# Attention in a macaron block: value products of two key blocks in one visit

## The chip, the cores and the metric

The kernel runs on one core of one Trainium2 chip. The metric is the device time of one execution in microseconds; below, us always means that. Where a time is quoted for a part of the kernel, it comes from one profiled execution.

## What is computed

A block of three residual stages over x of shape (4, 2048, 256), all in float32:

```python
x = x + 0.5 * ffn(layernorm(x))
x = x + attn(layernorm(x))
x = x + 0.5 * ffn(layernorm(x))

def attn(x):                       # 16 heads of 16, N = 2048, rotary q and k
    q, k, v = heads(x @ qkv_w.T + qkv_b)
    p = softmax((rotate(q) @ rotate(k).T) * 16 ** -0.5)
    return merge(p @ v) @ proj_w.T + proj_b

def ffn(x):                        # with x_prev, the token before
    r = sigmoid(mix(x, x_prev, mu_r) @ W_r.T)
    return r * (relu(mix(x, x_prev, mu_k) @ W_k.T) ** 2 @ W_v.T)
```

## The kernel before, in words

There are three stages. Stage 1 is the first ffn and the projection to q, k and v; stage 2 is the attention, 64 heads (16 heads of 4 batch entries) one after the other; stage 3 is the second ffn. Each engine has its own program, and engines wait for each other by semaphores that count finished instructions. TensorE executes its program strictly in the order written, so the order of calls in its program is the schedule.

A head has 16 steps, one for each block of 128 keys. In step `s` of head `n` TensorE computes the scores of that key block against all 2048 queries as four units of 512 queries (`score_unit`, L1010), which go to two PSUM banks in turn (`s_ps`). ScalarE takes each unit as it comes and writes its exponential into `probs` (L582); unit `j` may be computed only when the exponential of the unit two before has read the bank. `add_values` (L1019) multiplies the probabilities of a key block with the values: four products, one for each 512 queries, each 32 columns wide and each to its own 32 partitions of one PSUM bank (`o_ps`), where the 16 blocks of a head are added up. They are float32 and appear in the trace as two records each. The scores are bfloat16 products of operands that are split into three parts and stacked, which makes them exact enough.

Before the exponential a shift is needed, the maximum over the keys of each query. It is found from a second set of score products that run one to two heads ahead: `max_unit` (L891) computes 512 keys for 128 queries, four such units in each step, and VectorE reduces each pair of units to a maximum (L676). These use four other PSUM banks, so two pairs; a unit that begins a pair waits until the pair two before has been reduced. Head 63, and the second half of head 62, have no maxima left to find.

The order of a step in TensorE's program is: score units 0 and 1; the value products of the block before; score unit 2; one maxima unit; score unit 3; three maxima units; in some steps a small transpose or projection. The value products wait for the exponentials of their block (`exps`), and count up `pv` when they are done. ScalarE waits on `pv` before it overwrites the half of `probs` that two blocks share in turn; VectorE's `take_output` (L777) waits on it for the last block of a head, transposes `o_ps` and releases it (`o_read`); SP waits on it before it loads the slot of a finished head anew (`load_head`). Four heads make one round of a hardware loop on every engine.

`probs` lies in SBUF where stage 1 has other buffers; the q and k slots, and what is declared behind them, lie over buffers that only the first stage uses (`rot`, `split` and others).

Of the kernel before, what the change touches and what calls it, by code (L numbers as in the profile page):

```python
# [22 lines left out]
ACT = mybir.ActivationFunctionType  # L23
AX = mybir.AxisListType

P = 128
BATCH, SEQ, DIM = 4, 2048, 256
# [8 lines left out]
CHUNKS = TOKENS // CHUNK  # L36
# [5 lines left out]
KB = SEQ // P  # L42
QC = SEQ // 512
PAIRS = KB * 2
UNITS = KB * QC
HEADCOUNT = HEADS * BATCH
VCOLS = 32
EPS = 1e-5
SCALE = float(HD) ** -0.5
HALF_UNITS = UNITS // 2  # L50
# [3 lines left out]
def max_units(n, step):  # L54

    todo = [(1, u) for u in range(HALF_UNITS, UNITS)] + [(2, u) for u in range(HALF_UNITS)]
    if isinstance(n, int):
        todo = [t if n + t[0] < HEADCOUNT else None for t in todo]
    per = len(todo) // KB
    return [t for t in todo[per * step:per * step + per] if t]  # L60
# [17 lines left out]
def shift_step(n):  # L78

    return max_done(n) + 3  # L80


def macaron(nc, x, wqkv_t, bqk, bv2, wp_t, pb, wr_t, wk_t, wv_t, mu, cos, sin, ident, out):
# [8 lines left out]
    with ctx:  # L92
        def sb(name, shape, dt=F32, to=ctx):
            return to.enter_context(nc.sbuf_tensor(name, shape, dt))

        def sem(name):
            return ctx.enter_context(nc.semaphore(name))
# [27 lines left out]
        kact = sb("kact", [P, KO, CHUNK], F32, ffn_only)  # L125
        gate = sb("gate", [P, CT, DIM], F32, ffn_only)
        ffn_only.close()
        probs = sb("probs", [P, 2, QC, 512])

        vsl = sb("vsl", [P, BATCH, KB, VCOLS])  # L130
        ones = sb("ones", [P // 2, SHIFT * SEQ // (P // 2)], BF16)
# [21 lines left out]
        for b in range(1, BATCH):  # L153
            q_slot.append(sb(f"q_slot{b}", [P, SEQ], BF16))
            k_slot.append(sb(f"k_slot{b}", [P, SEQ], BF16))
        oT = sb("oT", [P, HD, VCOLS])
        rowsum = sb("rowsum", [P, HD])
        attn = sb("attn", [P, DIM])
        attnT = sb("attnT", [P, KO, P])

# [4 lines left out]
        m_ps, s_ps, o_ps = ps[:, 0:4, :], ps[:, 4:6, :], ps[:, 6, :]  # L165
# [45 lines left out]
        rot_s = sem("rot_s")  # L211
        part = [sem(f"part{n}") for n in range(PARTS)]
# [20 lines left out]
        pv = sem("pv")  # L233
# [21 lines left out]
        def at(i, j):  # L255

            return BCHUNKS * i + j, i + j // BCHUNKS, j % BCHUNKS
# [15 lines left out]
        def has(i, j, d):  # L273
            return inner(i, j) or 0 <= BCHUNKS * i + j + d < CHUNKS
# [4 lines left out]
        def head_steps(eng, step):  # L279

            step(0, 0, 0)
            with eng.Fori(0, HEADS - 1) as i:
                for k in range(1, 1 + BATCH):
                    step(BATCH * i + k, k % BATCH, i + k // BATCH)
            for k in range(1, BATCH):
                step(HEADCOUNT - BATCH + k, k, HEADS - 1)

        def known(n, v):
            return isinstance(n, int) and n == v

        def own_banks(n, s):

            return known(n, HEADCOUNT - 1) or (known(n, HEADCOUNT - 2) and s > max_done(n) + 1)

        def score_bank(n, s, j):
            return m_ps[:, j, :] if own_banks(n, s) and j >= 2 else s_ps[:, j % 2, :]
# [100 lines left out]
        def _(pool):  # L397
            nc.gpsimd.memset(eps[:, :], EPS).then_inc(const, 1)
            nc.gpsimd.memset(minus_half[:, :], -0.5).then_inc(const, 1)
# [74 lines left out]
        def _(act):  # L474
# [7 lines left out]
            def evacuate_T(f, i, j):  # L482

                c, b, q = at(i, j)
                for ko in range(KO):
                    act.wait_ge(f.tps, 2 * c + 1 + ko)
                    if has(i, j, -2):
                        act.wait_ge(f.mix, c)
                    nc.scalar.activation(xnT[:, q % 2, ko, 1:], t_ps[:, ko, :], ACT.Copy).then_inc(f.xnT, 1)
# [71 lines left out]
            def copy_shift(n):  # L561
                act.wait_ge(cps, n + 1)
                if not known(n, 0):
                    act.wait_ge(shift_ld, 16 * SHIFT * n)
                nc.scalar.activation(shiftT[:, :], c_ps[0:SHIFT * KB, :], ACT.Copy).then_inc(shiftT_s, 1)

            def copy_attn(n):
                act.wait_ge(aT_s, n + 1)
                nc.scalar.activation(attnT[:, :, :].rearrange("p k t -> p (k t)"),
                                     aT_ps.rearrange("p k t -> p (k t)"), ACT.Copy).then_inc(attnT_s, 1)  # L570
# [3 lines left out]
            def head(n, b, h):  # L574
                for s in range(KB):
                    if known(n, HEADCOUNT - 1) and s == OPEN_STEP:
                        evacuate_T(f2, 0, 0)
                    for j in range(QC):
                        act.wait_ge(sps, UNITS * n + QC * s + j + 1)
                        if j == 0 and not (known(n, 0) and s < 2):  # L580
                            act.wait_ge(pv, KB * n + s - 1)
                        nc.scalar.activation(probs[:, s % 2, j, :], score_bank(n, s, j), ACT.Exp,  # L582
                                             scale=SCALE).then_inc(exps, 1)
                    if s == ATTN_STEP and not known(n, 0):
                        copy_attn(n - 1)
                    if not known(n, HEADCOUNT - 1) and s == shift_step(n):
                        copy_shift(n + 1)
# [265 lines left out]
        def _(pe):  # L853
            def transpose_chunk(to, src, s_xn, s_tps, c):
                pe.wait_ge(s_xn, c + 1)
                for ko in range(KO):
                    for t in range(CT):
                        last = nc.tensor.transpose(to[:, ko, t * P:(t + 1) * P], src[:, t, ko * P:(ko + 1) * P], idf[:, :])  # L858
                    last.then_inc(s_tps, 1)
# [142 lines left out]
            def score_unit(n, b, s, j):  # L1002

                if own_banks(n, s) and j == 2 and not own_banks(n, s - 1):
                    pe.wait_ge(mxd, PAIRS * HEADCOUNT)
                if own_banks(n, s) and own_banks(n, s - 1):
                    pe.wait_ge(exps, UNITS * n + QC * (s - 1) + j + 1)
                elif not (known(n, 0) and s == 0 and j < 2):
                    pe.wait_ge(exps, UNITS * n + QC * s + j - 1)
                nc.tensor.matmul(score_bank(n, s, j), k_slot[b][0:FULL, s * P:(s + 1) * P],  # L1010
                                 q_slot[b][0:FULL, j * 512:(j + 1) * 512], start=True, stop=True).then_inc(sps, 1)

            def add_values(n, b, s):

                if s == 0 and not known(n, 0):
                    pe.wait_ge(o_read, n)
                for j in range(QC):
                    pe.wait_ge(exps, UNITS * n + QC * s + j + 1)
                    last = nc.tensor.matmul(o_ps[VCOLS * j:VCOLS * (j + 1), :], vsl[:, b, s, :], probs[:, s % 2, j, :],  # L1019
                                            start=s == 0, stop=s == KB - 1)  # L1020
                last.then_inc(pv, 1)

# [24 lines left out]
            def head(n, b, h):  # L1047
                if known(n, 0):
                    pe.wait_ge(ones_ld, 16)
                pe.wait_ge(shift_ld, 16 * SHIFT * (n + 1))  # L1050
                for s in range(KB):
                    if known(n, 0) and s == KB - 1:
                        pe.wait_ge(ones_ld, 16 * BATCH)
                    if known(n, HEADCOUNT - 1) and s == OPEN_STEP - 1:
                        transpose_chunk(t_ps, xn, f2.xn, f2.tps, 0)
                    score_unit(n, b, s, 0)
                    score_unit(n, b, s, 1)

                    if s:
                        add_values(n, b, s - 1)  # L1060
                    elif not known(n, 0):
                        add_values(n - 1, (b - 1) % BATCH, KB - 1)
                    score_unit(n, b, s, 2)
                    units = max_units(n, s)
                    for ahead, u in units[:1]:
                        max_unit(landed(n + ahead, h + (b + ahead) // BATCH), (b + ahead) % BATCH, u)
                    score_unit(n, b, s, 3)
                    for ahead, u in units[1:]:
                        max_unit(landed(n + ahead, h + (b + ahead) // BATCH), (b + ahead) % BATCH, u)
                    if s == ATTN_STEP and not known(n, 0):  # L1070
                        transpose_attn(n - 1)
                    if s == PROJECT_STEP and not known(n, 0):
                        project(n - 1)
                    if not known(n, HEADCOUNT - 1) and s == shift_step(n):
                        transpose_shift(n + 1)

            head_steps(pe, head)
            add_values(HEADCOUNT - 1, BATCH - 1, KB - 1)

            def step3(i, j):  # L1080
# [56 lines left out]
```

## Time and profile before

| | us |
|---|---|
| median of 3 runs | 3883.56 (3883.43 to 3883.62) |
| span of the profiled execution | 3875.7 |
| TensorE busy | 3670.7 (95%) |
| VectorE busy | 3122.6 (81%) |
| ScalarE busy | 2521.1 (65%) |
| stretch of the heads with maxima, start to end | about 593 to 3620 |

The span is from the first to the last instruction; the time of a run is measured around it. Busy is the union of an engine's instructions. Matmuls overlap each other in the trace: a product of 512 columns is recorded with some 380 ns while the next one starts some 216 ns after it, so for TensorE the starts tell more than the durations. In the rows, PE is TensorE, PEld its weight loads, DVE VectorE, ACT ScalarE, POOL GpSimd, SP SyncE; names such as `probs<-ps` are output and input.

### The profile page before, as it was taken

What the parts mean: (1) busy time and instruction counts of PE and PEld (TensorE: products, weight loads), DVE (VectorE), ACT (ScalarE), POOL (GpSimd) and SP (SyncE); (2) the same over time, 40 slices, a digit from 0 to 9 for tenths busy, and PEclk for the clock granted to TensorE, in tenths of its full rate; (3) what the DMA queues carried; (4) which work ended last, traced back from release to release, by engine and by line L of the source; (5) the groups of instructions that cost most, each with busy time, mean ns of one, the idle gap of its engine ahead of it and who ended that gap; (6) DMA issues with size and microseconds to landing.
All of it is one profiled execution on the core that took longest, in us unless ns stands there. A gap on an engine that the chain in (4) does not pass through costs nothing.

```text
span 3875.7 us, 63411 instructions
## 1 busy us (share of the span) xinstructions
PE 3670.7 (95%) x19008; PEld 1343.9 (35%) x19008; DVE 3122.6 (81%) x3617; ACT 2521.1 (65%) x4610; POOL 351.3 (9%) x265
## 2 busy tenths in 40 slices
PE   7777769999999999999999999999999999999999
PEld 4544432323232323232323232323232323233277
DVE  7888888878787888787878787878787878788477
ACT  3333326777777777777777777777777777777733
POOL 3555543000000000000000000000000000000000
PEclk9888879999999999999999999999999999999999
DMA  4111211000000000000000000000000000000011
GB/s 160 66 65 65 69 62 42 20 21 20 21 20 21 20 21 20 21 20 21 20 21 20 21 20 21 20 21 20 21 20 21 20 21 20 21 20 11 1 38 49
DMA packets 203820, 118.67 MB, mean 31 GB/s; under 512 B 140088, under 2 KB 190520, under 8 KB 203192
## 3 DMA queue, kind: packets, MB, share of 16 engines
q1 hardware_dynamic: 202344, 113.18, 10.1%
q8 instruction: 195, 3.19, 0.3%
q14 instruction: 177, 1.45, 0.1%
q10 hardware_dynamic: 1104, 0.85, 0.1%
HBM read 71.50 MB, written 41.94 MB: 29 GB/s over the span
## 4 chain that ended last, share of the span: by engine, by line
PE 89%; DVE 6%; issue 4%; POOL 1%; ACT 0%; DVEq 0%; ACTq 0%; POOLq 0%
PE ps L1010 27%; PE ps L1019 27%; PE ps L891 22%; PE ps L865 5%; PE ps L948 3%; PE ps L915 2%; PE ps L1033 1%; DVE xres L666 1%; DVE mx L676 1%; PE ps L858 1%; DVE xn L627 1%; DVE gate L663 1%; DVE bn L615 1%; DVE vout L717 0%; POOL rstd L411 0%
## 5 line engine op out<-in xcount | busy, mean ns | idle before, releaser
L676 DVE TENSOR_REDUCE mx<-ps 128x1 f32<-128x1024 f32 x2048 | 2412.6, 1219 | 527.7 <-PE ps L891 527.4
L582 ACT ACTIVATE probs<-ps 128x512 f32<-128x512 f32 x4096 | 2222.5, 595 | 822.4 <-PE ps L1010 819.2
L1010 PE MATMUL ps<-q_slot,k_slot 98*128 98x512 bf16 x4096 | 1436.7, 386 | 44.6 <-issue 43.7
L891 PE MATMUL ps<-k_slot,q_slot 96*128 96x512 bf16 x4096 | 1240.1, 384 | 24.2 <-DVE mx L676 19.2
L1019 PE MATMUL ps<-probs,vsl 128*32 128x512 f32 x8192 | 1113.3, 610 | 0.0
L1010 PEld LDWEIGHTS ps<-q_slot,k_slot 98*128 98x128 bf16 x4096 | 389.3, 97 | 1449.5 <-ACT probs L582 1154.8
L891 PEld LDWEIGHTS ps<-k_slot,q_slot 96*128 96x128 bf16 x4096 | 398.8, 98 | 423.3 <-DVE mx L676 46.5
L409 POOL TENSOR_TENSOR veps<-mv,eps 128x4 f32<-128x4 f32 x48 | 9.7, 201 | 3316.9 <-DVE mv L620 3316.9
L1019 PEld LDWEIGHTS ps<-probs,vsl 128*32 128x32 f32 x8192 | 166.3, 108 | 285.8 <-issue 275.8
L858 PE MATMUL ps<-idf,xn 128*128 128x128 f32 x384 | 64.4, 323 | 117.4 <-DVE xn L627 117.4
L627 DVE TENSOR_SCALAR xn<-xres,mv,rstd 128x256 f32 (+1 forms) x192 | 123.5, 705 | 24.8 <-POOL rstd L411 24.8
L948 PE MATMUL ps<-x2T,w_qkv 128*128 128x512 f32 x256 | 137.7, 687 | 0.3 <-ACT x2T L526 0.3
L915 PE MATMUL ps<-xk,w_k 128*128 128x512 f32 x256 | 117.7, 603 | 5.1 <-DVE xr_even L651 5.1
L865 PE MATMUL ps<-w_v,kact 128*128 128x256 f32 x512 | 117.9, 383 | 3.3 <-DVE xres L792 3.3
L497 ACT ACTIVATE relu<-ps 128x512 f32<-128x512 f32 x64 | 38.3, 599 | 126.8 <-PE ps L915 126.8
L777 DVE STREAM_TRANSPOSE oT<-ps 128x512 f32<-128x512 f32 x64 | 45.4, 709 | 81.9 <-PE ps L1019 70.3
L427 POOL TENSOR_TENSOR prod<-qkpre,sin_t 128x512 f32<-128x512 f32 x64 | 102.3, 1622 | 87.1 <-ACT qkpre L533 87.1
L533 ACT ACTIVATE qkpre<-ps,b_qk 128x512 f32<-128x512 f32 x64 | 44.0, 687 | 97.7 <-PE ps L948 97.6
L865 PEld LDWEIGHTS ps<-w_v,kact 128*128 128x128 f32 x512 | 98.4, 192 | 17.8 <-DVE xres L792 3.7
L858 PEld LDWEIGHTS ps<-idf,xn 128*128 128x128 f32 x384 | 54.7, 167 | 140.4 <-DVE xn L627 114.7
L541 ACT ACTIVATE split<-rot 128x2048 bf16<-128x2048 f32 x16 | 30.6, 1911 | 105.5 <-DVE rot L707 105.5
L666 DVE SCALAR_TENSOR_TENSOR xres<-gate,xres 128x512 f32 (+1 forms) x64 | 90.7, 1418 | 5.2 <-DVE gate L663 3.9
(59 smaller groups left out, 1546.2 us busy)
## 6 DMA issues: line engine op xcount, KB each, us to landing
qk_scr<-split SPq DMA_DIRECT2D x64, 384.0 KB, 3.5
k_slot<-qk_scr SPq DMA_DIRECT2D x384, 64.0 KB
q_slot<-qk_scr SPq DMA_DIRECT2D x64, 192.0 KB
v_scr<-vout SPq DMA_DIRECT2D x16, 512.0 KB, 2.9
q_slot<-qk_scr SPq DMA_DIRECT2D x64, 128.0 KB
vsl<-v_scr SPq DMA_DIRECT2D x64, 128.0 KB
out<-xres SPq DMA_DIRECT2D x16, 512.0 KB, 2.9
xres<-x SPq DMA_DIRECT2D x3, 2048.0 KB, 8.2
```

The source lines that it names most:

```text
L427: last = nc.gpsimd.tensor_tensor(prod[:, a, half, :], qkpre[:, a, 1 - half, :], sin_t[:, span], ALU.mult)
L582: nc.scalar.activation(probs[:, s % 2, j, :], score_bank(n, s, j), ACT.Exp, scale=SCALE).then_inc(exps, 1)
L627: last = nc.vector.tensor_scalar(to[:, t, :], xres[:, bass.ds(CT * c + t, 1), :].rearrange("p a d -> p (a d)"), mv[:, w, t, 0:1], rstd[:, ...
L666: nc.vector.scalar_tensor_tensor(out=xs, in0=g, scalar=0.25, in1=xs, op0=ALU.mult, op1=ALU.add).then_inc(f.out, 1)
L676: nc.vector.tensor_reduce(mx[:, b % 2, pair // 2, pair % 2:pair % 2 + 1], m_ps[:, k:k + 2, :].rearrange("p a n -> p (a n)"), AX.X, ALU.max ...
L858: last = nc.tensor.transpose(to[:, ko, t * P:(t + 1) * P], src[:, t, ko * P:(ko + 1) * P], idf[:, :])
L865: last = nc.tensor.matmul(to[:, t // 2, (t % 2) * DIM:(t % 2 + 1) * DIM], lhsT[:, ko, t * P:(t + 1) * P], w[:, ko, cols], start=ko == 0, s ...
L891: last = nc.tensor.matmul(m_ps[:, kc % 2 if early else kc, :], q_slot[b][0:STACK, qb * P:(qb + 1) * P], k_slot[b][0:STACK, kc * 512:(kc + ...
L915: last = nc.tensor.matmul(k_ps[:, mo, :], w_k[:, ko, mo * P:(mo + 1) * P], xk[:, par, ko, :], start=ko == 0, stop=ko == KO - 1)
L948: last = nc.tensor.matmul(k_ps[:, u % 2, :], w_qkv[:, ko, u * P:(u + 1) * P], x2T[:, ko, :], start=ko == 0, stop=ko == KO - 1)
L1010: nc.tensor.matmul(score_bank(n, s, j), k_slot[b][0:FULL, s * P:(s + 1) * P], q_slot[b][0:FULL, j * 512:(j + 1) * 512], start=True, stop=T ...
L1019: last = nc.tensor.matmul(o_ps[VCOLS * j:VCOLS * (j + 1), :], vsl[:, b, s, :], probs[:, s % 2, j, :], start=s == 0, stop=s == KB - 1)
```

## The change

TensorE's program no longer adds the values of one block in each step. In every second step (even `s`) it adds those of the two blocks before, one after the other in the place where one stood; in odd steps it goes from score unit 1 straight to score unit 2. In step 0 of a head these are the last two blocks of the head before, and after the last head the last two are added at the end. All other calls keep their places.

For that the probabilities of four blocks are held instead of two: a second tile, `probs_odd`, is declared behind the q and k slots, and blocks go to the two tiles in pairs. ScalarE's wait on `pv` is for the block four before instead of two before. As `probs_odd` lies over buffers of stage 1, ScalarE waits once, in step 2 of head 0, for the last uses of `rot` and `split`.

```diff
+PROBS = 4
-        probs = sb("probs", [P, 2, QC, 512])
+        probs = [sb("probs_even", [P, 2, QC, 512])]
...
+        probs.append(sb("probs_odd", [P, 2, QC, 512]))
...
                 for s in range(KB):
...
+                    if known(n, 0) and s == 2:
+                        act.wait_ge(part[2], CHUNKS)
+                        act.wait_ge(rot_s, CHUNKS)
                     for j in range(QC):
                         act.wait_ge(sps, UNITS * n + QC * s + j + 1)
-                        if j == 0 and not (known(n, 0) and s < 2):
-                            act.wait_ge(pv, KB * n + s - 1)
-                        nc.scalar.activation(probs[:, s % 2, j, :], score_bank(n, s, j), ACT.Exp,
+                        if j == 0 and not (known(n, 0) and s < PROBS):
+                            act.wait_ge(pv, KB * n + s - PROBS + 1)
+                        nc.scalar.activation(probs[s // 2 % 2][:, s % 2, j, :], score_bank(n, s, j), ACT.Exp,
                                              scale=SCALE).then_inc(exps, 1)
...
-                    last = nc.tensor.matmul(o_ps[VCOLS * j:VCOLS * (j + 1), :], vsl[:, b, s, :], probs[:, s % 2, j, :],
+                    last = nc.tensor.matmul(o_ps[VCOLS * j:VCOLS * (j + 1), :], vsl[:, b, s, :], probs[s // 2 % 2][:, s % 2, j, :],
...
-                    if s:
+                    if s and s % 2 == 0:
+                        add_values(n, b, s - 2)
                         add_values(n, b, s - 1)
-                    elif not known(n, 0):
+                    elif s == 0 and not known(n, 0):
+                        add_values(n - 1, (b - 1) % BATCH, KB - 2)
                         add_values(n - 1, (b - 1) % BATCH, KB - 1)
...
             head_steps(pe, head)
+            add_values(HEADCOUNT - 1, BATCH - 1, KB - 2)
             add_values(HEADCOUNT - 1, BATCH - 1, KB - 1)
```

## Rows read from the trace of the kernel before

**Rows 1.** The page, parts 1, 4 and 5: busy time, the chain, the costliest groups.
```profile
PE 3670.7 (95%) x19008; PEld 1343.9 (35%) x19008; DVE 3122.6 (81%) x3617; ACT 2521.1 (65%) x4610; POOL 351.3 (9%) x265
...
PE ps L1010 27%; PE ps L1019 27%; PE ps L891 22%; PE ps L865 5%; PE ps L948 3%; PE ps L915 2%; PE ps L1033 1%; DVE xres L666 1%; DVE mx L676 1%; PE ps L858 1%; DVE xn L627 1%; DVE gate L663 1%; DVE bn L615 1%; DVE vout L717 0%; POOL rstd L411 0%
...
L676 DVE TENSOR_REDUCE mx<-ps 128x1 f32<-128x1024 f32 x2048 | 2412.6, 1219 | 527.7 <-PE ps L891 527.4
L582 ACT ACTIVATE probs<-ps 128x512 f32<-128x512 f32 x4096 | 2222.5, 595 | 822.4 <-PE ps L1010 819.2
```

**Rows 2.** Busy time by stage: stretch, length, PE, PEld, DVE, ACT, POOL, clock, DMA.
```profile
643.00:3597.00 2954.00, 2910.05 (x16032) 896.98 (x16031) 2403.52 (x2378) 2152.78 (x4024) 0.00 (x0) 0.99 0.08 20
```

**Rows 3.** Timeline, 1985 to 1992: start, duration, instruction, count, idle before and releaser.
```profile
1985.31 0.64 PE L1010 MATMUL ps<-q_slot,k_slot 98*128 98x512 bf16 x2
1985.56 0.10 PEld L1010 LDWEIGHTS ps<-q_slot,k_slot 98*128 98x128 bf16 x1 [0.37 <-ACT probs L582]
1985.81 1.09 ACT L582 ACTIVATE probs<-ps 128x512 f32<-128x512 f32 x2 [0.30 <-PE ps L1010]
...
1985.88 1.06 PE L1019 MATMUL ps<-probs,vsl 128*32 128x512 f32 x8
...
1986.88 0.39 PE L1010 MATMUL ps<-q_slot,k_slot 98*128 98x512 bf16 x1
...
1987.31 1.08 ACT L582 ACTIVATE probs<-ps 128x512 f32<-128x512 f32 x2 [0.41 <-PE ps L1010]
1987.33 0.38 PE L1010 MATMUL ps<-q_slot,k_slot 98*128 98x512 bf16 x1
...
1987.55 0.81 PE L891 MATMUL ps<-k_slot,q_slot 96*128 96x512 bf16 x3
1987.96 2.36 DVE L676 TENSOR_REDUCE mx<-ps 128x1 f32<-128x1024 f32 x2 [0.53 <-PE ps L891]
...
1988.20 0.64 PE L1010 MATMUL ps<-q_slot,k_slot 98*128 98x512 bf16 x2
1988.44 0.10 PEld L1010 LDWEIGHTS ps<-q_slot,k_slot 98*128 98x128 bf16 x1 [0.37 <-ACT probs L582]
...
1991.08 0.64 PE L1010 MATMUL ps<-q_slot,k_slot 98*128 98x512 bf16 x2
```

**Rows 4.** Timeline, 689.2 to 690.3, cut so that one visit's halves stand apart.
```profile
689.16 0.64 PE L1019 MATMUL ps<-probs,vsl 128*32 128x512 f32 x4
...
689.61 0.61 PE L1019 MATMUL ps<-probs,vsl 128*32 128x512 f32 x4
```

**Rows 5.** Timeline, 574 to 594: maxima alone, until head 0 begins at 593.
```profile
575.67 18.83 DVE L676 TENSOR_REDUCE mx<-ps 128x1 f32<-128x1024 f32 x16 [1.34 <-PE ps L891]
...
576.95 2.17 PE L891 MATMUL ps<-k_slot,q_slot 96*128 96x512 bf16 x4 [0.47 <-DVE mx L676]
...
590.83 2.79 SPq L323 DMA_DIRECT2D qk_scr<-split  x4
```

**Rows 6.** Timeline, 1997 to 2001: one loop end and the visit after it.
```profile
1997.64 0.60 PE L1010 MATMUL ps<-q_slot,k_slot 98*128 98x512 bf16 x2 [3.51 <-issue]
...
1998.17 1.93 PE L1019 MATMUL ps<-probs,vsl 128*32 128x512 f32 x8
...
2000.17 0.72 DVE L777 STREAM_TRANSPOSE oT<-ps 128x512 f32<-128x512 f32 x1 [4.08 <-PE ps L1019]
```

**Rows 7.** Timeline, 3645 to 3650: a step of the last head.
```profile
3646.15 1.04 PE L1010 MATMUL ps<-q_slot,k_slot 98*128 98x512 bf16 x4
...
3648.69 1.04 PE L1010 MATMUL ps<-q_slot,k_slot 98*128 98x512 bf16 x4
```

**Rows 8.** Busy time and granted clock of three stretches; columns as in the second group.
```profile
300.00:400.00 100.00, 77.07 (x273) 50.63 (x273) 86.30 (x149) 36.35 (x50) 55.61 (x31) 0.86 0.20 69
1998.20:2001.40 3.20, 3.20 (x13) 0.71 (x13) 0.72 (x1) 1.63 (x3) 0.00 (x0) 0.50 0.03 8
...
3641.00:3680.00 39.00, 38.90 (x195) 11.81 (x194) 12.09 (x38) 32.21 (x64) 2.43 (x4) 1.00 0.00 1
```

## The prediction

> **What bounds the kernel now.** I read the page first [rows 1]. TensorE is busy for 95% of the span, and its score products (L1010), value products (L1019) and maxima products (L891) carry 27, 27 and 22% of the chain that ended last. VectorE's reductions (L676) and ScalarE's exponentials (L582) idle mostly because they wait for TensorE. Next, the stretch of the heads as a whole [rows 2]: 2910 of 2954 us TensorE-busy, so this is the stage to argue about, and it is 76% of the time. Then one plain step in order of time [rows 3]. I write S0 to S3 for the four score products of a step, V for the visit of four value products, M0 to M3 for the maxima products, and exp0 to exp3 for the exponentials. TensorE's order is S0 S1 V S2 M0 S3 M1 M2 M3. From S0 to the S0 two steps on is 1991.08 - 1985.31 = 5.77 us, 2.885 us a step. TensorE stands still in it for next to nothing: S1 starts 0.25 us after S0, where other neighbours are 0.22 apart, because S1 reuses the bank that exp3 has just read. So the step is TensorE's own time, but ScalarE is only 0.03 us behind. That is the number to watch: V is the time in which exp0 and exp1 run, and the change takes V out of every second step.
>
> **The pieces, from the rows.** All in us.
> - S1 to V 0.32 (1985.56 to 1985.88), V to S2 1.00, S2 to M1 0.67, S2 to the next S0 1.32, M1 to the next S0 0.65, S3 to the next S0 0.87 [rows 3].
> - Inside V, the second four records start 0.45 after the first four (689.16 to 689.61) [rows 4]. Each value product is two records, so one block is 2 x 0.45 = 0.90 of streaming. Around it, entry costs 0.32 - 0.22 = 0.10 and exit 1.00 - 0.90 = 0.10.
> - S0 to the start of exp0 is 0.50, S2 to exp2 0.43; two exponentials back to back take 1.08 [rows 3], and one takes 0.60 [rows 1]. A score product that waits for its bank starts 0.05 after the exponential ends (1987.31 + 1.08 = 1988.39, load at 1988.44) [rows 3].
> - M1 to the first reduction is 0.41 (1987.55 to 1987.96), and two reductions take 2.36 [rows 3]. How soon a maxima product follows the reduction that frees its banks can't be seen in a plain step, since none waits there. It is seen ahead of the heads, where nothing but maxima runs: the first reduction starts at 575.67 and lasts 1.22 [rows 1], the product that needs its banks starts at 576.95, so 0.06 later [rows 5].
>
> **The even step, with two blocks of value products.** No wait remains on S1, so S0 to V is 0.22 + 0.32 = 0.54. V to S2 becomes 1.00 + 0.90 = 1.90 if the second block joins the first as the two passes of one block join. The step is 0.54 + 1.90 + 1.32 = 3.76, with M1 at 0.54 + 1.90 + 0.67 = 3.11. The trace of before shows no two visits in a row: at the low end the join costs nothing beyond the passes (below that nothing, as no row shows passes closer than 0.45), at the high end a whole entry and exit, 0.20. I take the low end, as the second pass of a visit already changes the weights of all four column strips, and that is the nearest row.
>
> The Trainium skill, "TensorEngine Tiling (Array Packing)", section Key Properties, says that changing the tiling mode drains the engine; the 0.20 around each visit agrees with it, and by it alone the change would save one drain per pair (the first rival).
>
> **The odd step, without value products.** Two chains run here, and both are longer than TensorE's own 8 x 0.22 = 1.73.
> - ScalarE. S0 at 0, exp0 from 0.50, exp1 ends at 0.50 + 1.08 = 1.58, S3 at 1.63 (it reuses exp1's bank), next S0 at 1.63 + 0.87 = 2.50. S2 likewise starts only at 0.50 + 0.60 + 0.05 = 1.15, where it now has 0.22 after S1 to come. V used to cover just this.
> - VectorE. There are banks for two pairs of maxima. M2 of the odd step needs the second reduction of the even step, which has been fed late, behind the long visit: M1 of the even step 3.11, + 0.41, + 2.36, + 0.06 = 5.94, and the next S0 is M2 to S0 later, 0.65 - 0.22 = 0.43, at 6.37. The odd step is thus 6.37 - 3.76 = 2.61.
> VectorE's chain ends last, by 0.11. The other engines then have slack: in the even step TensorE is alone for 1.90 and both queues run dry.
>
> A pair of steps: 6.37 against 5.77, so +0.60. Heads 0 to 61 and the first half of head 62 have maxima: 62 x 16 + 8 = 1000 steps, 500 pairs: +300 us.
>
> **What else moves.**
> - ScalarE's wait for the value products is loosened to four blocks back, done at least a step earlier; it stays as a wait that holds nobody. The two waits added at step 2 of head 0 are for stage 1: the store that itself waits for the last part leaves at 590.83, ahead of head 0 [rows 5]. Zero.
> - VectorE's transpose of the output waits for the last block, now the second of the visit in step 0; behind it stand that step's reductions. The visit ends at 0.54 + 1.06 + 0.90 = 2.50; the transpose follows a visit by 0.07 and takes 0.72 (at 2000.17) [rows 6], so it ends at 3.29, before the first reduction can start at 3.11 + 0.41 = 3.52. Zero; without that cover up to 0.9 a head.
> - SP's loads of a later head wait for the same count and go out 0.9 later; behind them stands the store of the shift, which goes only in step 10, and the head just loaded is first read by maxima products more than a whole head later (two heads ahead of the running one, in its second half). Zero.
> - TensorE's small products after M3 (step 10) lie in an even step, and the odd step's margin of 0.11 absorbs part: up to 62 x 0.11 = 7 us back; taken as -5.
> - At the loop ends (every fourth head) TensorE stands for 3.5, and the visit after it takes 1.93 in place of 1.06 [rows 6]: the granted clock there is 0.50, that is 1.2 GHz [rows 8]. The second block of that visit now falls partly there too (at most +0.9), and products behind it no longer do. Fifteen ends: taken as +3.
> - The last one and a half heads have no maxima. There a step is 2.54 (3648.69 - 3646.15), longer than TensorE's own 4 x 0.22 + 1.10 = 1.98 [rows 7], so ScalarE holds it; with a double visit it stops once in two steps and not twice. The gain is at most twelve pairs x 2 x (2.54 - 1.98) = 13 us; taken as -4.
>
> Sum: +300 - 5 + 3 - 4 = +294. The profiled execution's span is 3875.7 us and the median of the runs 3883.6, 7.9 more, around the span; the sum goes on the span (4169.7) and the same 7.9 on top: **4177.6 us**.
>
> **Rivals.**
> - The change does what its order suggests and the waits are hidden: a pair keeps TensorE's time and loses one entry and exit, 5.77 - 0.20 - 0.06 (both waits of S1) = 5.51, so -0.26 x 500 = -130, **3754 us**, faster. Its place is S2 of the odd step; it decides there: exp0 would have to be done when S2 comes, 0.44 after S0, and the rows give 1.15. For it: TensorE is 95% busy and its visits carry 0.20 each. 3%.
> - The odd step is held by throughput alone, the two reductions' 2.36, as exponentials and reductions queue up over the long visit: 3.76 + 2.36 = 6.12, +0.35 x 500 = +175, less 6: **4053 us**. Against it: there are two score banks and two pairs of maxima banks, so nothing can be queued. 4%. The Trainium skill, "TensorEngine Tiling (Array Packing)", section PSUM Bottleneck, warns that tiling speeds up TensorE and not the emptying of PSUM; no run here shows yet by how much that holds this kernel.
> - VectorE's wait is not there and ScalarE's chain holds the odd step: 3.76 + 2.50 = 6.26, +0.49 x 500 = 245 - 6: **4123 us**. 9%.
> - The join of the two visits costs a whole entry and exit: +0.20 a pair, **4278 us**. 8%.
> - The granted clock falls. In the pair TensorE idles from S1's end (0.22 + 0.39) to S2 (1.15), 0.54 of 6.37. For it: at 300 to 400 us, TensorE is 77% busy and the mean clock 0.86. Against it: in the last head, whose steps wait for ScalarE as well [rows 7], it is 1.00 [rows 8]. A pair at 1.2 GHz would have a visit and products twice as long, some 3.5 us more; one pair in ten is thus 175 us, **4350 us** and more. 5%.
> - It all balances, within 0.2%: an odd step of 5.77 - 3.76 = 2.01, shorter than either chain and than the reductions themselves. 2%.
>
> **How the numbers follow.** My forecast has 69%, and is the likeliest. The range reaches from ScalarE's chain alone (4123, a little below for the roundings of 0.01 in terms that count 500 times) to the full join (4278): 4112 to 4285, which holds 69 + 9 + 8 = 86%. A difference under 0.2% is about what a measurement of this kernel can't tell from no change. Faster 3%, within 0.2% 2%, slower 95%.
>
> **What would show it.** In the changed trace: two visits in a row with S2 1.90 after V; even steps of 3.76 and odd ones of 2.61; in the odd steps S2 released by an exponential and M2 by a reduction; TensorE's busy share down and the reductions' total unchanged; longer idle of VectorE and ScalarE in the even step. An odd step of 2.50 with M2 never waiting would show VectorE's chain wrong; S2 2.10 after V the join; odd steps near 1.73 the whole argument.

## The result, and the profile after

| | before | after |
|---|---|---|
| median, us | 3883.49 | 4165.42 |
| span of the profiled execution, us | 3875.7 | 4164.0 |
| TensorE busy | 95% | 89% |

The changed kernel is slower: 1.0731 times the time before (95% interval 1.0716 to 1.0747), 282 us by the medians, 288 us from span to span. The forecast was 4177.6 us, the range 4112 to 4285.

The page of the changed kernel, parts 1, 4 and 5, against [rows 1]. Two lines of the page before stand ahead of it, from parts 4 and 5:

```profile
PE 89%; DVE 6%; issue 4%; POOL 1%; ACT 0%; DVEq 0%; ACTq 0%; POOLq 0%
...
L1010 PE MATMUL ps<-q_slot,k_slot 98*128 98x512 bf16 x4096 | 1436.7, 386 | 44.6 <-issue 43.7
```

```profile
PE 3700.8 (89%) x19008; PEld 1349.5 (32%) x19008; DVE 3127.1 (75%) x3617; ACT 2515.4 (60%) x4610; POOL 350.6 (8%) x265
...
PE 80%; ACT 8%; DVE 6%; issue 5%; POOL 1%; ACTq 0%; DVEq 0%; POOLq 0%
...
L681 DVE TENSOR_REDUCE mx<-ps 128x1 f32<-128x1024 f32 x2048 | 2413.2, 1220 | 763.2 <-PE ps L896 753.4
L1015 PE MATMUL ps<-q_slot,k_slot 98*128 98x512 bf16 x4096 | 1431.0, 387 | 301.7 <-ACT probs_even L587 126.5
```

The work is the same: VectorE 3127.1 us busy against 3122.6, and the reductions take as long as before. What has grown is waiting. ScalarE has come into the chain that ended last with 8%, and the score products stand still for 302 us where they stood 45 us before, which were the loop ends. VectorE keeps its 6% of the chain, although the forecast has it end last in the odd step; the rows below show why the chain passes it by. The stretch of the heads, 643 to 3880, tells who waits for whom (the view of waits: total us, times, longest), and its TensorE-busy time against [rows 2]:

```profile
PEld ps L896 <- DVE mx L681: 200.3, 488, 0.5
PE ps L1015 <- ACT probs_even L587: 123.0, 244, 0.6
PE ps L1015 <- ACT probs_odd L587: 120.8, 244, 0.6
```

```profile
643.00:3880.00 3237.00, 2944.38 (x16039) 903.95 (x16040) 2408.42 (x2379) 2150.02 (x4026) 0.00 (x0) 0.99 0.07 18
```

There are two of these waits in each pair of steps (the stretch holds 488 pairs), 488 times each: a score product waits for ScalarE, 243.8 / 488 = 0.50 us each, and a maxima product for VectorE. Idle TensorE in the stretch: 3237 - 2944 = 293 us, against 2954 - 2910 = 44 before.

One pair of steps of the changed kernel in order of time (L1015 are scores, L1024 values, L896 maxima), which answers to [rows 3]:

```profile
1799.53 0.60 PE L1015 MATMUL ps<-q_slot,k_slot 98*128 98x512 bf16 x2
...
1800.06 1.92 PE L1024 MATMUL ps<-probs_odd,vsl 128*32 128x512 f32 x16
1800.51 0.13 PEld L1024 LDWEIGHTS ps<-probs_odd,vsl 128*32 128x32 f32 x4 [0.30 <-issue]
1800.94 0.13 PEld L1024 LDWEIGHTS ps<-probs_odd,vsl 128*32 128x32 f32 x4 [0.30 <-issue]
...
1801.92 0.39 PE L1015 MATMUL ps<-q_slot,k_slot 98*128 98x512 bf16 x1
...
1802.58 0.81 PE L896 MATMUL ps<-k_slot,q_slot 96*128 96x512 bf16 x3
1803.00 2.36 DVE L681 TENSOR_REDUCE mx<-ps 128x1 f32<-128x1024 f32 x2 [1.34 <-PE ps L896]
...
1803.23 0.64 PE L1015 MATMUL ps<-q_slot,k_slot 98*128 98x512 bf16 x2
...
1803.73 2.16 ACT L587 ACTIVATE probs_even<-ps 128x512 f32<-128x512 f32 x4 [0.30 <-PE ps L1015]
...
1804.38 0.39 PE L1015 MATMUL ps<-q_slot,k_slot 98*128 98x512 bf16 x1 [0.51 <-ACT probs_even L587]
...
1804.87 0.39 PE L1015 MATMUL ps<-q_slot,k_slot 98*128 98x512 bf16 x1
...
1805.09 0.92 PE L896 MATMUL ps<-k_slot,q_slot 96*128 96x512 bf16 x3
1805.41 0.11 PEld L896 LDWEIGHTS ps<-k_slot,q_slot 96*128 96x128 bf16 x2 [0.43 <-DVE mx L681]
...
1805.85 0.60 PE L1015 MATMUL ps<-q_slot,k_slot 98*128 98x512 bf16 x2
```

The even step, 1799.53 to 1803.23, takes 3.70 us, with two visits in a row and S2 1.86 after their start. The odd step, 1803.23 to 1805.85, takes 2.62. In it S2 starts 1.15 after S0, S3 at 1.64, both behind exponentials, and M2 comes only when the second reduction of the even step is over (1803.00 + 2.36 = 1805.36, its weights load at 1805.41). Ahead of that, VectorE had been idle for 1.34, as nothing reached it during the visits. M2's wait shows as idle time of the weight loads alone: the record of M1, from 1805.09 on and some 0.38 long as all of them, is not over when M2 begins, so TensorE counts as busy, and the chain does not turn to VectorE. A pair: 6.32 against 5.77.

### The profile page after: what moved, and what is told of

Read it like the earlier page. It is cut to its first block, busy times and chain, and to the rows that moved or that the text cites. A ratio compares the mean times of both kernels' runs of the same rounds, so it can differ in the third digit from the quotient of the medians.

```text
span 4164.0 us, 63470 instructions
## 1 busy us (share of the span) xinstructions
PE 3700.8 (89%) x19008; PEld 1349.5 (32%) x19008; DVE 3127.1 (75%) x3617; ACT 2515.4 (60%) x4610; POOL 350.6 (8%) x265
## 4 chain that ended last, share of the span: by engine, by line
PE 80%; ACT 8%; DVE 6%; issue 5%; POOL 1%; ACTq 0%; DVEq 0%; POOLq 0%
PE ps L1024 23%; PE ps L1015 23%; PE ps L896 22%; PE ps L870 4%; ACT probs_odd L587 4%; ACT probs_even L587 4%; PE ps L953 3%; PE ps L920 1%; PE ps L1038 1%; DVE xres L671 1%; DVE mx L681 1%; PE ps L863 1%; DVE xn L632 1%; DVE gate L668 1%; DVE bn L620 0%
## 5 line engine op out<-in xcount | busy, mean ns | idle before, releaser
L1015 PE MATMUL ps<-q_slot,k_slot 98*128 98x512 bf16 x4096 | 1431.0, 387 | 301.7 <-ACT probs_even L587 126.5
L587 ACT ACTIVATE probs_even<-ps 128x512 f32<-128x512 f32 x2048 | 1109.8, 595 | 562.6 <-PE ps L1015 562.5
L587 ACT ACTIVATE probs_odd<-ps 128x512 f32<-128x512 f32 x2048 | 1108.8, 595 | 538.1 <-PE ps L1015 534.8
L896 PE MATMUL ps<-k_slot,q_slot 96*128 96x512 bf16 x4096 | 1289.9, 384 | 25.3 <-DVE mx L681 19.0
L1015 PEld LDWEIGHTS ps<-q_slot,k_slot 98*128 98x128 bf16 x4096 | 389.0, 97 | 1491.3 <-ACT probs_odd L587 620.7
L1024 PE MATMUL ps<-probs_odd,vsl 128*32 128x512 f32 x4096 | 513.9, 620 | 0.0
L896 PEld LDWEIGHTS ps<-k_slot,q_slot 96*128 96x128 bf16 x4096 | 361.8, 98 | 449.9 <-DVE mx L681 251.5
L1024 PE MATMUL ps<-probs_even,vsl 128*32 128x512 f32 x4096 | 494.2, 600 | 0.0
L1024 PEld LDWEIGHTS ps<-probs_odd,vsl 128*32 128x32 f32 x4096 | 110.1, 111 | 253.4 <-issue 241.5
L1024 PEld LDWEIGHTS ps<-probs_even,vsl 128*32 128x32 f32 x4096 | 107.3, 109 | 247.3 <-issue 243.0
```

Of the source, the lines that this page charges most:

```text
L587: nc.scalar.activation(probs[s // 2 % 2][:, s % 2, j, :], score_bank(n, s, j), ACT.Exp, scale=SCALE).then_inc(exps, 1)
L896: last = nc.tensor.matmul(m_ps[:, kc % 2 if early else kc, :], q_slot[b][0:STACK, qb * P:(qb + 1) * P], k_slot[b][0:STACK, kc * 512:(kc + ...
```

## Experiments

In all of them the theory is the forecast's: the odd step is held by two chains of delays side by side, VectorE's through the two pairs of maxima banks (2.62) and, just under it, ScalarE's through the two score banks (2.50). Rivals: amounts of work, one chain alone, the second tile of probabilities, or the double visit as such. Step lengths below are from S0 to S0 in the traces, in a loop round without a loop end.

**One cut at each chain, then both.** The edits in the changed kernel:

```diff
 # half of each reduction
-                                        m_ps[:, k:k + 2, :].rearrange("p a n -> p (a n)"), AX.X, ALU.max).then_inc(mxd, 1)
+                                        m_ps[:, k, :], AX.X, ALU.max).then_inc(mxd, 1)
 # half of each exponential, from head 1 on
+                        w = 512 if known(n, 0) else 256
-                        nc.scalar.activation(probs[s // 2 % 2][:, s % 2, j, :], score_bank(n, s, j), ACT.Exp,
+                        nc.scalar.activation(probs[s // 2 % 2][:, s % 2, j, 0:w], score_bank(n, s, j)[:, 0:w], ACT.Exp,
```

> The changed kernel, but each reduction reads one of its pair's two banks (512 of 1024 columns), so half of each maximum is left out; all products stay. Theory: the odd step is 2.62 us because its third maxima product waits for the second reduction of the even step; with that wait gone the scores' chain through the two banks and ScalarE holds it at 2.50. Pair 6.32 - 0.12 = 6.20, 500 pairs: 4165 - 60 = 4105 us (within 12). Rival, the amount of VectorE's work holds the odd step: with reductions of some 0.6 us each, ScalarE's amount of 4 x 0.49 = 1.98 would be next, 4165 - 0.64 x 500 = 3845 us. Rival, VectorE has no part in it: 4165 us.

> The changed kernel, but from head 1 on each exponential covers 256 of its 512 columns, so half of the probabilities is left out (stale); reductions and products stay. Theory: the reductions' chain holds the odd step at 2.62 whatever ScalarE does, so the heads with maxima keep their time and only the last one and a half heads, which ScalarE holds, gain some 10 us: 4155 us (within 12). Rival, ScalarE alone holds the odd step: S2 0.95 after S0, S3 at 1.27, next S0 at 2.13, so 4165 - 0.49 x 500 = 3920 us.

> The changed kernel with both cuts: half of each maximum and, from head 1 on, half of the probabilities left out. Theory: two chains stand side by side in the odd step, so together the cuts bring much more than the 60 + 10 of one and the other: the scores' chain with exponentials of some 0.4 us gives an odd step of 2.13, pair 5.83, 4165 - 245 - 10 = 3910 us (within 25). Rival, the effects simply add: about 4095 us. Rival, no chain of delays but amounts of work: odd step at TensorE's own 1.73, about 3710 us.

| | odd step | median | against the changed kernel |
|---|---|---|---|
| changed kernel | 2.62 | 4165.42 | |
| reductions halved | 2.51 | 4095.62 | -70 |
| exponentials halved | 2.62 | 4143.71 | -22 |
| both halved | 2.25 | 3959.43 | -206 |

Halving VectorE's work in the odd step takes 0.11 from it and no more: the wait behind the reduction is gone, and the scores' chain stands behind it at the 2.50 that it was worked out to be. An odd step with reductions halved; S2 is still released by an exponential, and the maxima products now run on without a stop:

```profile
1774.05 0.64 PE L1015 MATMUL ps<-q_slot,k_slot 98*128 98x512 bf16 x2
...
1775.20 0.39 PE L1015 MATMUL ps<-q_slot,k_slot 98*128 98x512 bf16 x1 [0.50 <-ACT probs_even L587]
...
1775.91 0.81 PE L896 MATMUL ps<-k_slot,q_slot 96*128 96x512 bf16 x3
...
1776.56 0.60 PE L1015 MATMUL ps<-q_slot,k_slot 98*128 98x512 bf16 x2
```

Of the 70 us, about 9 lie ahead of the heads, where maxima run alone: the first score starts at 583.5 there, against 592.3. The heads give 53 more (50.94 us a head in place of 51.80, 62 times; step 11, which has no wait for VectorE to lose, gains nothing), and some 8 lie at the loop ends, in head 0 and in the last heads. That the rest comes to the forecast 60 is thus in part luck. Halving the exponentials moves nothing in the odd step: S2 comes earlier, the third maxima product waits all the longer (0.70 in place of 0.43), and the pair ends when the reduction does. With the exponentials out of the way the chain that ended last goes through VectorE, 19% in place of 6%, at an odd step of the same 2.62: it is VectorE that holds it. From its page and its trace:

```profile
PE 63%; DVE 19%; issue 15%; ACT 1%; DVEq 1%; POOL 1%; ACTq 0%; POOLq 0%
...
1801.81 0.39 PE L1016 MATMUL ps<-q_slot,k_slot 98*128 98x512 bf16 x1 [0.34 <-ACT probs_even L588]
...
1803.05 0.11 PEld L897 LDWEIGHTS ps<-k_slot,q_slot 96*128 96x128 bf16 x2 [0.70 <-DVE mx L682]
```

Its 22 us come from elsewhere: the last head and a half, which ScalarE holds (an even and an odd step there take 2.90 + 0.98 in place of 3.11 + 1.61, some 10 us in sum), and step 11, which step 10's transpose has relieved of VectorE's wait (2.37 in place of 2.52, so 0.15 x 62 = 9 us); the remaining 3 lie at the loop ends. The expected 4155 had counted the first of these alone.

Both together bring 206, far more than 70 + 22, as two chains side by side must. The 255 that I expected were too many by 49. The odd step was to be 2.13 and is 2.25, which is 0.12 x 500 = 60 us; the 9 us ahead of the heads, which I had not counted, go against them. The odd step:

```profile
1728.93 0.60 PE L1016 MATMUL ps<-q_slot,k_slot 98*128 98x512 bf16 x2
...
1729.43 0.66 ACT L588 ACTIVATE probs_even<-ps 128x256 f32<-128x256 f32 x2 [0.56 <-PE ps L1016]
...
1729.87 0.39 PE L1016 MATMUL ps<-q_slot,k_slot 98*128 98x512 bf16 x1 [0.34 <-ACT probs_even L588]
...
1730.32 0.38 PE L1016 MATMUL ps<-q_slot,k_slot 98*128 98x512 bf16 x1
...
1731.18 0.60 PE L1016 MATMUL ps<-q_slot,k_slot 98*128 98x512 bf16 x2
```

S2 waits 0.94 after S0, as worked out; but S3 no longer waits for exp1 (over at 1729.43 + 0.66 = 1730.09), it only stands behind S2 and M0 in TensorE's order, 0.45 later. From S2 on the odd step is TensorE's own 1.31. So even with half of ScalarE's and VectorE's work left out, one round trip through one bank keeps a pair at 3.70 + 2.25 = 5.95, over the 5.77 of single visits.

**The order or the tile.** The second tile, the loosened wait and the two waits in head 0 stay; the values are added as before:

```diff
-                    if s and s % 2 == 0:
-                        add_values(n, b, s - 2)
+                    if s:
                         add_values(n, b, s - 1)
-                    elif s == 0 and not known(n, 0):
-                        add_values(n - 1, (b - 1) % BATCH, KB - 2)
+                    elif not known(n, 0):
                         add_values(n - 1, (b - 1) % BATCH, KB - 1)
...
-            add_values(HEADCOUNT - 1, BATCH - 1, KB - 2)
```

> The changed kernel with the order of the kernel before (the values of one block in each step), while the probabilities of four blocks stay held, with the second tile, the looser wait on the value products and the two waits in head 0. Theory: all of the loss is the order: 3883 us (within 8). Rival, the second tile, its place or the changed waits cost part of the 282 us: up to 4165 us.

3883.53 us, 1.0001 times the time before (0.9992 to 1.0011). Holding four blocks costs nothing; all of the loss is the order.

**Double visits with free score banks.** If the banks decide, the same order must gain where the scores have four. The maxima inside the heads are left out of both kernels, so that scores alternate over four banks in every step. Cut from the diff: heads 0 and 1 have all their maxima ahead of the heads, later heads use old shifts and the exponent's scale is a thousandth, so their results are not the attention's; and TensorE waits once a head for the head's loads.

```diff
-    return [t for t in todo[per * step:per * step + per] if t]
+    return []
...
-            return known(n, HEADCOUNT - 1) or (known(n, HEADCOUNT - 2) and s > max_done(n) + 1)
+            return True
```

> The kernel before without the maxima products and reductions inside the heads (heads 0 and 1 have theirs ahead; later heads use stale shifts, and the exponentials' scale is a thousandth so that they stay finite), so the scores have four banks in every step as in the last head. Theory: steps as in the last head of the kernel before, 5.08 a pair: 64 heads of about 41.7 plus loop ends and what lies outside the heads, about 3545 us (within 40). It is the base for the next kernel.

> The changed kernel with the same left out (no maxima inside the heads, stale shifts, scale of a thousandth): four score banks and double visits. Theory: what decides the sign is whether the odd step's scores find free banks; here they do, and double visits gain what the last heads of the two traces show, 5.08 - 4.72 = 0.36 a pair, so 0.36 x 512 = 184 us less than the kernel with single visits, about 3360 us. Rival, two visits back to back cost something by themselves, or hold back ScalarE in any case: not faster than the kernel with single visits, 3545 us or more.

Single visits take 3479.17 us, double visits 3328.81: here the change gains 150 us. A pair is 2.54 + 2.54 = 5.08 with single and 3.11 + 1.62 = 4.73 with double visits, the forecast 0.36 within 0.01. Double visits, and behind them the scores of two steps running on:

```profile
1510.52 1.92 PE L1021 MATMUL ps<-probs_odd,vsl 128*32 128x512 f32 x16
...
1512.38 2.94 PE L1012 MATMUL ps<-q_slot,k_slot 98*128 98x512 bf16 x8
1512.80 3.04 ACT L586 ACTIVATE probs_even<-ps 128x512 f32<-128x512 f32 x6 [0.74 <-PE ps L1012]
...
1515.24 1.92 PE L1021 MATMUL ps<-probs_even,vsl 128*32 128x512 f32 x16
```

ScalarE goes through six exponentials without a stop here, where it does two or four in the changed kernel. Both absolute times were below the expected 3545 and 3360, the first by 66 where I had allowed 40. The heads are shorter than I had counted from the last head (40.99 us a head with single visits, against 41.7, so 45 us), and a loop end costs 3.3 us with single and 5.2 us with double visits, on the average of fourteen, where it is 4.8 in the kernel before. That takes back 27 us of the 63 x 2.76 = 174 us by which the heads from 40.99 to 38.23 differ, and 147 of the 150 us are accounted for.

The two runs show that double visits are no loss in themselves, and that they gain where the scores have four banks. They do not show the score banks by themselves: the maxima take their products and VectorE's reductions with them. Scores on four banks beside maxima on four were not run.

**Filling the odd step.** Nothing is left out; the eight maxima products of a pair are spread otherwise (`maxima(k)` issues the next k of them; the double visit between the first two lines, and the lines that go, are cut):

```diff
+                    if s % 2 == 0:
...
+                        score_unit(n, b, s, 2)
+                        maxima(2)
+                        score_unit(n, b, s, 3)
+                    else:
+                        units = units[2:]
+                        score_unit(n, b, s, 0)
+                        maxima(2)
+                        score_unit(n, b, s, 1)
+                        maxima(1)
+                        score_unit(n, b, s, 2)
+                        maxima(1)
+                        score_unit(n, b, s, 3)
+                        maxima(2)
```

> The changed kernel with the maxima products spread otherwise: two behind the double visit, six in the odd step between its scores; nothing is left out. Theory: these products fill the time in which the odd step's scores wait for ScalarE, and VectorE is fed later but more evenly; worked through with the same delays, a pair is 6.10 in place of 6.32, 4165 - 110 = 4055 us (within 20), still slower than the kernel before, as the scores' round trip through two banks stays. Rival, the odd step's idle time is not made by these waits: 4165 us or more. Rival, the order makes good the whole loss: 3883 us or less.

4047.70 us, 118 under the changed kernel and 1.0431 times the time before (1.0414 to 1.0449). A pair is 3.47 + 2.64 = 6.11, and 6.10 was worked out. From the page (part 4) and one pair:

```profile
PE 64%; DVE 19%; issue 15%; ACT 1%; POOL 1%; DVEq 0%; ACTq 0%; POOLq 0%
...
1755.80 0.61 PE L1015 MATMUL ps<-q_slot,k_slot 98*128 98x512 bf16 x2
...
1758.62 3.44 ACT L587 ACTIVATE probs_even<-ps 128x512 f32<-128x512 f32 x6 [1.25 <-PE ps L1015]
...
1759.06 3.49 DVE L681 TENSOR_REDUCE mx<-ps 128x1 f32<-128x1024 f32 x3 [1.50 <-PE ps L896]
1759.27 0.10 PEld L1015 LDWEIGHTS ps<-q_slot,k_slot 98*128 98x128 bf16 x1 [0.53 <-ACT probs_even L587]
...
1761.47 0.11 PEld L896 LDWEIGHTS ps<-k_slot,q_slot 96*128 96x128 bf16 x2 [0.37 <-DVE mx L681]
...
1761.91 0.60 PE L1015 MATMUL ps<-q_slot,k_slot 98*128 98x512 bf16 x2
```

Maxima products cover the scores' waits: the chain that ended last has ScalarE at 1% now. So the loss that remains is not put down rightly in the expectation, to the scores' round trip. The chain goes through VectorE, 19%: it idles 1.50 during the visits, and does the four reductions of the pair without a stop in the 4.6 that are left of it (the line above shows three of them). The last two maxima products wait for it (1761.47), and the next S0 stands behind them. Whether the scores' round trip alone would hold this order above 5.77 was not tried.

## Why the prediction was right, and which terms were off

- What bounds the kernel: the odd step's two chains, as put. Shown by the trace after (S2 1.15 after S0, S3 1.64, both as worked out; M2 behind the reduction, 488 times), and by the runs that cut one chain, the other and both: 2.51, 2.62 and 2.25. With both cut, part of the odd step is TensorE's own order, as told above.
- That ScalarE's chain stands 0.11 below VectorE's: shown; with VectorE's wait gone the odd step shrank by 0.11, from 2.62 to 2.51.
- The even step was over-sized: 3.76 against 3.70. The failing term is V to S2, 1.90 against 1.86; the other 0.02 are roundings. I took each further pass at the 0.45 that separates the first two; the passes after the second follow at 0.43 (1800.51 to 1800.94). So two visits back to back join without a cost, and a little better than that. A pair is +0.55 to +0.56 and not +0.60: head by head, 51.80 against 47.35 us inside a loop round, so 4.45 x 62 heads + 2.2 for the half of head 62 = 278 us, where I had 300 - 5. The 5 for step 10 were right (its pair is +0.48, from 5.99 to 6.47), so the pair's size is what was off.
- Loop ends: +3 was too little. There are fourteen and not fifteen, and they cost 5.6 us each in place of 4.8, so some 11 us (5.1 each in the trace with single visits and four blocks, so part of this is the spread between executions). Head 0 costs another 2. At the loop ends both blocks of the visit run at 1.2 GHz in whole or in part, 3.41 to 3.64 us long in place of 1.92 (shown in the last section); the first visit of head 0 takes 3.64 too.
- The last heads: -4 expected, -1.5 measured. There double visits gain, 4.72 a pair in place of 5.08, which the run without maxima shows for a whole kernel. The sum of these, 278 + 11 + 2 - 1.5, is 289.5; the heads begin 0.75 earlier, and the spans differ by 288. So 17 us too many in the pairs stand against some 11 too few elsewhere: that the sum of 294 comes so near is in part luck.
- The 7.9 us "around the span" was not around it: an execution takes 1.8 us more than its span (4165.79 against 4164.0 for the changed kernel, 3884.47 against 3882.7 with single visits and four blocks). The 3875.7 before was a quicker execution than the median, and adding its whole distance put 6 us too much on top.
- The first rival had its mechanism right and its condition unmet: a visit's entry and exit are saved. Two single visits take 2 x (0.32 + 1.00) = 2.64 us from S1 to S2, a double one 0.32 + 1.86 = 2.18 and the plain S1 to S2 of the odd step, were nothing to wait for, 0.22: 0.24 us less a pair. By the rule of the Trainium skill, "TensorEngine Tiling (Array Packing)", section Key Properties, on the drain between tiling modes, that saving was to be had, and the rows agree with it. But S2 of the odd step comes at 1.15, 0.71 later than the 0.44 at which it might, and that wait is gone in the run with four score banks and no maxima.
- The rival of throughput alone, 4053 us, fell: the odd step takes 2.62 and not the 2.36 of its two reductions, and VectorE is idle 1.34 us in each even step.
- The granted clock did not fall inside the heads (0.99 in the stretch, as before).

What stays open: why TensorE stays at 1.2 GHz longer behind some loop ends than behind others was not tried.

## What to carry to other kernels

Work between two uses of a small set of banks is also the cover for the round trip through them; before work is bunched to save a switch, write down for the emptied stretch how soon each bank is free again (product to reader, reader's time, back to the product), for each reader by itself. A second chain just under the first caps what removing the first can give: 0.11 us here, although VectorE's work was halved. And a reader that is starved during the bunch, then fed all at once, is a bound even at 76% busy, as VectorE is in the run that spreads the maxima.

## What was not expected of the hardware

Back-to-back visits of four 32-column products join more closely than the two passes of one: 0.43 us a pass from the second on, against 0.45 between the first two.

At the two loop ends below, with TensorE idle for 3.3 and 3.8 us, the granted clock goes to 0.50, that is 1.2 GHz, and comes back after different times. They are from the changed kernel, in order of time:

```profile
1706.93 0.76 PE L1015 MATMUL ps<-q_slot,k_slot 98*128 98x512 bf16 x2 [3.31 <-issue]
1707.62 3.41 PE L1024 MATMUL ps<-probs_odd,vsl 128*32 128x512 f32 x16
...
1919.73 1.03 PE L1015 MATMUL ps<-q_slot,k_slot 98*128 98x512 bf16 x2 [3.79 <-issue]
...
1920.69 3.64 PE L1024 MATMUL ps<-probs_odd,vsl 128*32 128x512 f32 x16
```

and the clock behind them (stretch, length, then busy times by engine, clock, DMA):

```profile
1707.30:1710.60 3.30, 3.30 (x18) 0.60 (x16) 0.00 (x0) 1.08 (x2) 0.00 (x0) 0.50 0.03 10
1710.70:1712.00 1.30, 1.30 (x9) 0.50 (x6) 0.72 (x1) 0.61 (x2) 0.00 (x0) 1.00 0.00 0
...
1922.40:1925.60 3.20, 3.20 (x16) 0.71 (x9) 0.72 (x1) 0.60 (x1) 0.00 (x0) 0.50 0.00 0
1926.00:1930.00 4.00, 3.45 (x20) 1.08 (x22) 3.97 (x5) 3.15 (x7) 0.00 (x0) 1.00 0.31 93
```

At the first, TensorE is at 2.4 GHz again 3.8 us after it went on. At the second it is still at 1.2 GHz some 6 us after, though it had not stopped in between. A double visit behind a loop end is exposed to whichever of the two it is; I had priced the loop ends as if the clock came back as in [rows 6] each time.
